# One ring of four slots for layer 0's first scan, a mask converted once, zero products and self-attention in row groups

## The edit

Layer 0's first scan uses the same four-slot ring as layer 1's, and keys (two chunks at a time) and values (eight tiles at a time) take slots of it. First loads are reordered over two queues. The mask is loaded once in full width, converted by GpSimd, and copied to its place in SBUF by 16 DMAs. Zero products (bf16 matmuls of zeros, 512 columns) are put behind the last fills of a first scan and into the small stages of layer 1. Self-attention multiplies per row group of 32 features, with the queries written out per head within a row group; banks change. Biases are added ahead of the wait for their operand.

```diff
-NWARM = 10
+NWARM = 8
...
+K2 = [tuple(range(c, min(c + 2, NC))) for c in range(2, NC, 2)]
+SCORE_AT, KEY_AT, VALUE_AT = ([], []), ([], []), ([], [])
+for _l in range(2):
+    _at = 0
+    for _f in range(NA // 2):
+        SCORE_AT[_l].extend((_at, _at + 1))
+        _at += 2
+        if _l == 0 and _f % 4 == 1 and len(KEY_AT[0]) < len(K2):
+            KEY_AT[0].append(_at)
+            _at += 1
+        if _f % (3 if _l else 4) == (1 if _l else 2) and len(VALUE_AT[_l]) < len(V8):
+            VALUE_AT[_l].append(_at)
+            _at += 1
+    while len(VALUE_AT[_l]) < len(V8):
+        VALUE_AT[_l].append(_at)
         _at += 1
...
+        def ring_bank(place):
+            return 2 * (place % 4)
...
+            sp.dma_start(mask_raw[:, 0, :], mask).then_inc(raw_in[0], 16)
+            sp.dma_start(mask_raw[:, 1, :], mask_cols).then_inc(raw_in[1], 16)
+
+            sp.wait_ge(mask_ready, 1)
+            for half in range(2):
+                for part in range(2):
+                    for j in range(NRG):
+                        sp.dma_start(mask_add[rg(j), half, part * MH:(part + 1) * MH],
+                                     mask_half[rg(2 * half + part), :]).then_inc(mask_spread, 16)
+            sp.wait_ge(mask_ready, 2)
+            sp.wait_ge(mask_spread, 16 * 4 * NRG)
             sp.dma_start(w12, f0w12).then_inc(w0_sem, 16)
...
+            nc.gpsimd.tensor_scalar(mask_half[:, :], mask_raw[:, 0, :], 0.0, MASKED, ALU.is_equal, ALU.mult).then_inc(mask_ready, 1)
+            pool.wait_ge(raw_in[1], 16)
+            nc.gpsimd.tensor_scalar(mask_t[:, :], mask_raw[:, 1, :], 0.0, MASKED, ALU.is_equal, ALU.mult).then_inc(mask_ready, 1)
...
+            def take_k2(g):
+                cs = K2[g]
+                a, b, bank = CHUNKS[cs[0]][0], CHUNKS[cs[-1]][1], ring_bank(KEY_AT[0][g])
+                act.wait_ge(k_ps, cs[-1] + 1)
+                nc.scalar.activation(kall[:, a:b].rearrange("p (b n) -> p b n", n=W), PS[:, bank:bank + len(cs), :],
+                                     ACT.Copy).then_inc(k_ready, len(cs))
...
-            convert_masks()
...
-                link(nc.vector.tensor_copy(qkT[:, :, :], PS[:, 2, 0:2 * L].rearrange("p (a l) -> p a l", a=2)))
-                half = [D, NP, L]
-                for a in range(2):
-                    nc.vector.tensor_tensor(out=kbd[:, NP * a:NP * (a + 1), :], in0=qkT[:, 1, None, :].to_broadcast(half),
-                                            in1=con["head"][:, NP * a:NP * (a + 1), None].to_broadcast(half),
-                                            op=ALU.mult).then_inc(kbd_ready, 1)
+                nc.vector.tensor_copy(sa_kT[:, :], PS[:, 7, L:2 * L]).then_inc(heads_ready, 1)
+                nc.vector.tensor_tensor(out=sa_qa[:, :, :], in0=PS[:, 7, None, 0:L].to_broadcast([128, HG, L]),
+                                        in1=con["hmask"][:, :, None].to_broadcast([128, HG, L]), op=ALU.mult).then_inc(heads_ready, 1)
...
+            def keep_busy(n, bank=6):
+                for _ in range(n):
+                    nc.tensor.matmul(PS[:, bank, :], zeros_b[:, 0:128], zeros_b[:, :], start=True, stop=True, skip_group_check=True)
...
+            def project_k2(g):
+                bank = ring_bank(KEY_AT[0][g])
+                ring_free(0, KEY_AT[0][g])
+                for n, c in enumerate(K2[g]):
+                    a, b = CHUNKS[c]
+                    for i, (lo, hi) in enumerate(CTX_PIECES):
+                        if lo == a:
+                            pe.wait_ge(ctx_in[i], 16)
+                    nc.tensor.matmul(PS[:, bank + n, :], mat["wk0"], ctx_all[:, a:b], start=True, stop=True).then_inc(k_ps, 1)
...
-            def pass_a():
-                pe.wait_ge(qa_ready, 1)
-                for c in range(NC):
-                    pe.wait_ge(k_ready, c + 1)
-                    fill_a(0, c, 0)
-                    if c + 1 < NC:
-                        project_k(0, c + 1)
-                    if c >= 1:
-                        fill_a(0, c, 1)
-                    project_v(0, c)
...
+            def pass_a(l):
+                pe.wait_ge(qa_ready, l + 1)
                 for f in range(NA // 2):
-                    if f == 1:
+                    c, p = (f + 1) // 2, (f + 1) % 2 if f else 0
+                    if l == 0:
+                        pe.wait_ge(k_ready, c + 1)
+                    elif f == 1:
 
                         pe.wait_ge(k_ready, 2 * NC)
-                    fill_a(1, (f + 1) // 2, (f + 1) % 2 if f else 0)
...
+                    fill_a(l, c, p)
+                    at = SCORE_AT[l][2 * f + 1] + 1
+                    if at in KEY_AT[l]:
+                        project_k2(KEY_AT[l].index(at))
+                        at += 1
+                    if at in VALUE_AT[l]:
+                        project_v8(l, VALUE_AT[l].index(at))
+
+
+            def between_scans(l):
+                bank = ring_bank(SCORE_AT[l][NA - 3])
+                for left in (2, 1, 0):
+                    pe.wait_ge(a_used, NA * (l + 1) - left)
+                    keep_busy(5, bank)
 
             def shift(l):
 
-                pe.wait_ge(v_ready, NC + len(V8) * l)
+                between_scans(l)
+                pe.wait_ge(v_ready, len(V8) * (l + 1))
                 pe.wait_ge(mpart_ready, l + 1)
...
+                elif n == 1:
+                    keep_busy(4)
+                else:
+                    keep_busy(8)
...
-                for a in range(2):
-                    pe.wait_ge(kbd_ready, 2 * s + a + 1)
-                    ins = nc.tensor.matmul(PS[L * a:L * (a + 1), 3, :], qkT[:, 0, :],
-                                           kbd[:, NP * a:NP * (a + 1), :].rearrange("p h l -> p (h l)"), start=True, stop=True)
+                pe.wait_ge(heads_ready, 2 * s + 2)
+                for u in range(2):
+                    for j in range(NRG):
+                        ins = nc.tensor.matmul(PS[:, j, L * u:L * (u + 1)], sa_qa[rg(j), 2 * u:2 * u + 2, :].rearrange("p a l -> p (a l)"),
+                                               sa_kT[rg(j), :], start=True, stop=True)
                 ins.then_inc(ss_ps, 1)
+                if s:
+                    keep_busy(6)
...
             warm_up()
+            first_k()
             pe.wait_ge(first_cons_sem, 16)
-            first_k()
             transposed_norm(0)
             queries(0)
-            pass_a()
+            project_k(0, 1)
+            pass_a(0)
```

More of the change, by code:

```diff
@@ L59 @@
 NOT_ASSIGNED = -1e30
[L64 to L70, removed]
+K2 = [tuple(range(c, min(c + 2, NC))) for c in range(2, NC, 2)]
[13 more added lines that the diff above has]
+        VALUE_AT[_l].append(_at)
         _at += 1
-assert len(V1_PLACE) == len(V8)
+assert len(KEY_AT[0]) == len(K2)
 def columns(widths):
@@ L163, in perceiver @@
         rope_b = sb("rope_b", [L, 2 * D])
[L164 to L167, removed]
+        sa_kT = sb("sa_kT", [D, L])
+        sa_qa = sb("sa_qa", [128, HG, L])
+        shifted = sb("shifted", [128, NP * L])
         sa_negm = sb("sa_negm", [128, NP])
@@ L223, in perceiver @@
         ao_biased = sem("ao_biased")
-        qk_ps, sv_ps, qk_ready, vbd_ready, qkT_ps, kbd_ready = (sem(n) for n in
-            ("qk_ps", "sv_ps", "qk_ready", "vbd_ready", "qkT_ps", "kbd_ready"))
+        qk_ps, sv_ps, qk_ready, vbd_ready, qkT_ps, heads_ready = (sem(n) for n in
+            ("qk_ps", "sv_ps", "qk_ready", "vbd_ready", "qkT_ps", "heads_ready"))
         ss_ps, shifted_ready, sp_ready, spT_ps, spT_ready, sa_pv = (sem(n) for n in
@@ L263, in _ @@
             sp.dma_start(b1[:, :, :].rearrange("p a n -> p (a n)"), b1_in).then_inc(b1_sem, 16)
[L266 to L275, removed]
+            sp.dma_start(mask_raw[:, 0, :], mask).then_inc(raw_in[0], 16)
[8 more added lines that the diff above has]
+            sp.wait_ge(mask_spread, 16 * 4 * NRG)
             sp.dma_start(w12, f0w12).then_inc(w0_sem, 16)
             sp.wait_ge(k_ps, 2 * NC)
-            sp.wait_ge(v_ps, NC + len(V8))
+            sp.wait_ge(v_ps, 2 * len(V8))
             sp.dma_start(w13s, f1w13).then_inc(w1_sem, 16)
@@ L362, in _ @@
             take_k(0, 0)
-            pass_a()
+            take_k(0, 1)
+            for g in range(len(K2)):
+                take_k2(g)
+                take_v8(0, g)
+            take_v8(0, len(V8) - 1)
             exps(0)
@@ L482, in mask_scores @@
                         op=ALU.add).then_inc(masked_ready, 1)
[L484 to L491, removed]
             def open_latents():
-                dve.wait_ge(mask_ready, 4)
+                dve.wait_ge(mask_spread, 16 * 4 * NRG)
                 link(nc.vector.tensor_reduce(out=mask_max[:, :], in_=mask_add[:, :, :], axis=AX.X, op=ALU.max))
@@ L542, in self_attention @@
                 dve.wait_ge(sv_ps, s + 1)
-                for j in range(2):
-                    ins = nc.vector.tensor_copy(vbd[L * j:L * (j + 1), :, j, 0:HD],
```

(84 more changed lines are left out.)

86 lines of the change are left out of this document (34 added, 52 removed).

## The computation

```python
x = x + _L0_xattn_ref(ctx_1024, _layernorm(x), ...)   # queries from x, keys and values from ctx
x = x + _L0_attn_ref(_layernorm(x), ...)              # with rotary positions
x = x + _L0_ffn_ref(_layernorm(x), ...)               # 8 experts, top 1
x = x + _L1_xattn_ref(_layernorm(x), ctx_1024, ctx_1024, mask, ...)
x = x + _L1_attn_ref(_layernorm(x), ...)
x = x + _L1_ffn_ref(_layernorm(x), ...)               # 16 experts, top 2, and 2 shared
# cross-attention, per head
score = jnp.einsum('bhqd,bhkd->bhqk', q, k) / jnp.sqrt(dh)
score = jnp.where(mask == 0, -1e9, score)             # layer 1 only; mask is 64 x 6272, int32
out = jnp.einsum('bhqk,bhkd->bhqd', jax.nn.softmax(score, axis=-1), v)
```

## Baseline

| what | value |
|---|---|
| time, median of 3 runs | 360.17 us (359.09 to 365.62) |
| the profiled execution's own time | 362.26 us |
| its span | 360.5 us |
| TensorE, VectorE, ScalarE busy | 83%, 67%, 39% of the span |
| GpSimd busy | 5.0 us |
| mean granted TensorE clock | 0.938 |
| row maxima, L449 | 96 reductions, 111.7 us, 1220 ns each |
| layer 0's second scan, 77.2 to 140.5 us | TensorE busy 56.73 us, clock 0.99 |
| "issue" pieces of the chain in that scan | 1.73 us at 91.17, 1.39 us at 98.53 |
| self-attention scores of layer 0, L943 | 1.60 us on the chain |
| mask to bf16, L488 | 4 operations, 7.1 us |

### One profiled run, no edit

One profiled execution on the slowest core, in us unless ns is written; L12 is line 12 of the kernel. 1 busy time (PEld: TensorE's weight loads), 2 busy tenths in 40 slices (PEclk: granted clock), 3 DMA queues, 4 the chain that ended last, 5 costly groups with the idle time before them and its releaser, 6 DMA issues.

```text
span 360.5 us, 8427 instructions
## 1 busy us (share of the span) xinstructions
PE 300.0 (83%) x3813; PEld 165.9 (46%) x3813; DVE 240.8 (67%) x322; ACT 139.6 (39%) x168; POOL 5.0 (1%) x12
## 2 busy tenths in 40 slices
PE   7988989759789998989988887658889889666796
PEld 4534433326466666335454444225556556433243
DVE  3599999971188001554489999967898898643544
ACT  1122222128668885332212111005877877400220
POOL 2000000000000000000000000000000000000000
PEclk9999999989999999899999999976999999955599
DMA  7994000029965000000000000980000000000000
GB/s 277 393 219 96 0 3 0 2 63 205 270 237 236 4 4 2 0 0 2 2 0 2 0 3 2 405 380 2 4 2 3 4 2 2 3 2 0 0 0 5
DMA packets 2837, 25.51 MB, mean 71 GB/s; under 512 B 497, under 2 KB 1009, under 8 KB 1394
## 3 DMA queue, kind: packets, MB, share of 16 engines
q1 hardware_dynamic: 2514, 24.72, 21.0%
q10 hardware_dynamic: 288, 0.26, 0.2%
HBM read 24.94 MB, written 0.03 MB: 69 GB/s over the span
## 4 chain that ended last, share of the span: by engine, by line
PE 52%; DVE 29%; ACT 10%; issue 9%; POOL 0%; POOLq 0%; DVEq 0%
DVE row_max L449 17%; PE PS L796 11%; PE PS L855 10%; ACT probs L347 9%; DVE b L478 7%; PE PS L850 4%; PE PS L872 4%; PE PS L771 3%; PE PS L744 3%; PE PS L1052 2%; PE PS L790 2%; PE PS L1071 1%; PE PS L1099 1%; PE PS L1006 1%; PE PS L985 1%
## 5 line engine op out<-in xcount | busy, mean ns | idle before, releaser
L449 DVE TENSOR_REDUCE row_max<-PS 128x2 f32<-128x1024 f32 x96 | 111.7, 1220 | 11.0 <-PE PS L796 9.7
L872 PE MATMUL PS<-probs,vall 128*9 128x64 f32 (+1 forms) x1568 | 59.8, 279 | 10.2 <-ACT probs L347 7.1
L478 DVE TENSOR_TENSOR b<-PS,mask_t 128x1024 f32<-128x1024 f32 (+1 forms) x50 | 57.9, 1199 | 12.1 <-PE PS L855 11.6
L347 ACT ACTIVATE probs<-b 128x1024 f32<-128x1024 f32 (+1 forms) x50 | 51.9, 1040 | 35.1 <-DVE b L478 33.3
L796 PE MATMUL PS<-kall,qa 32*128 32x512 f32 (+1 forms) x416 | 54.4, 599 | 8.2 <-DVE row_max L449 7.6
L872 PEld LDWEIGHTS PS<-probs,vall 128*9 128x9 f32 (+1 forms) x1568 | 36.9, 98 | 40.6 <-ACT probs L347 26.2
L347 ACT ACTIVATE probs<-PS 128x1024 f32<-128x1024 f32 (+1 forms) x50 | 47.5, 1004 | 20.0 <-PE PS L855 20.0
L855 PE MATMUL PS<-qa,kall 32*128 32x256 f32 x784 | 53.6, 391 | 0.0
L855 PEld LDWEIGHTS PS<-qa,kall 32*128 32x128 f32 x784 | 40.5, 194 | 3.4
L796 PEld LDWEIGHTS PS<-kall,qa 32*128 32x128 f32 x416 | 18.9, 191 | 23.5 <-DVE row_max L449 14.0
L744 PE MATMUL PS<-region,mats 128*128 128x512 f32 (+1 forms) x52 | 29.2, 659 | 0.0
(11 more groups left out here) (167 smaller groups left out, 211.6 us busy)
## 6 DMA issues: line engine op xcount, KB each, us to landing
region<-mask_in SPq DMA_DIRECT2D x16, 392.0 KB, 15.1
region<-f1w SPq DMA_DIRECT2D x1, 4608.0 KB, 13.5
region<-f0w SPq DMA_DIRECT2D x1, 4096.0 KB, 13.3
region<-f1w SPq DMA_DIRECT2D x1, 2304.0 KB, 18.6
region<-mask_cols SPq DMA_DIRECT2D x1, 1568.0 KB, 10.6
region<-ctx_t SPq DMA_DIRECT2D x1, 1536.0 KB, 10.0
region<-ctx_t SPq DMA_DIRECT2D x1, 1024.0 KB, 6.8
b<-b_in SPq DMA_DIRECT2D x1, 1024.0 KB, 13.9
```

What stands on the lines that cost most here:

```text
L347: nc.scalar.activation(probs[:, n % PRING, 0:2 * W].rearrange("p (b n) -> p b n", b=2)[:, :, 0:w], src, ACT.Exp, scale=SCALE).then_inc(p_r ...
L449: nc.vector.tensor_reduce(out=row_max[:, p, 2 * s:2 * s + 2, c], in_=PS[:, b:b + 2, :], axis=AX.X, op=ALU.max).then_inc(a_used, 1)
L478: nc.vector.tensor_tensor(out=open_scores[:, n % 2, 0:2 * w].rearrange("p (r a x) -> p r a x", r=2, a=HG), in0=PS[:, b:b + 2, 0:w].rearran ...
L872: ins = nc.tensor.matmul(PS[RG * g:RG * g + m, 6, W // 2 * s + ha * L:W // 2 * s + hb * L], vall[:, t * NV + (HG * j + ha) * (HD + 1):t * ...
```

## A guess before measuring

The prediction took most of the kernel to be bound by chains through VectorE, with gains at the edges. Its terms (start 2, zero products 3.5, self-attentions 2.7 and 1.7, tail 4, mask 1) summed to 15 us: 345 us, range 338 to 353.

## On the chip

New time over old: 0.9726, so faster.

| what | before | after |
|---|---|---|
| time, median of 4 runs | 359.75 us (359.09 to 365.62) | 350.21 us (347.78 to 350.48) |
| ratio of the times | | 0.9726, interval 0.9669 to 0.9783 |
| the profiled execution: time, span | 362.26 us, 360.5 us | 350.13 us, 348.3 us |
| mean granted clock of that execution | 0.938 | 0.975 |

The kernel is 2.7% faster, 9.5 us by the medians; the two profiled spans are 12.2 us apart, since the profiled execution of before was itself 2.5 us over its median.

A forecast was written before the change was run, and what follows sets the result against it.

The forecast's parts named there:

- the mask's term: Layer 0's second scan: of 3 us that TensorE stalls during the mask's fetch, 1 us gained; move to GpSimd off the path.
- the tail's clock: Layer 1's tail: of 16.5 us at clock 0.50, the upper level gives back 4 us in small matmuls and their neighbours.
- the two self-attentions: Narrower key product and shorter row-group matmuls save about 2.7 us in layer 1, and 1.7 in layer 0 at full clock.
- the start: Before the first full score fill: chunk 0's values no longer ahead, 1.7 us; shorter warm-up adds little; together 2 us.
- The zero products behind the first scans: They keep TensorE's upper level into second scans: two batches, one value group in layer 1, one batch in layer 0; 3.5 us.
- the way to a slower kernel: Clock stays low, zero products take twice as long and delay matmuls, ring costs 0.5 us per value group: 364 us; slower 0.02.
- the four-slot ring in layer 0's first scan: Layer 0's first scan: never letting VectorE wait saves 1 us, a value group behind a key group may cost it; 0 counted.
- The reason given, that VectorE has no room: Layer 0's first scan: VectorE busy 56.7 of 59.9 us, with 48 large reductions of about 1.22 us.
- The 1.7 us of the value group: Start of layer 0's first scan: chunk 0's values no longer ahead of the first full score fill, 1.7 us.

## Review

### Why the prediction was right, and which of its terms were not

The time was forecast at 345 us in a range of 338 to 353, faster by over 2% with 0.87; it is 350.21 us, 2.7% faster. The direction held. The gain is 9.5 us instead of 15, and it does not come from where most of it was expected. That it fell into the range is partly luck: the mask's term was sized too low, and those of the tail's clock, the two self-attentions and the start too high.

**The main cause of the gain is the mask.** Before, it came in loads of 32 rows to 32 partitions, half of them during layer 0's second scan, and TensorE stalled twice there, for 1.73 and 1.39 us, in the midst of groups whose operands were ready. With the old mask path put back into the changed kernel it took 353.9 us instead of 350.2; the new path alone, on the kernel before, took 357.3 us against 360.8. So 3.5 to 3.7 of the 9.5 us are the mask's by the medians (2.7 to 2.9 by the ratios to the kernel before on the same chip), the largest single part that whole times have shown. What stalls TensorE are the loads in pieces: with such loads added to the changed kernel and nothing converted, layer 0's second scan took 65.96 us instead of 60.33, with a stall of 3.15 us; with whole loads in the same place it kept 60.33 us on GpSimd's conversion and, in a single run, 60.80 us on VectorE's. Copies inside SBUF that filled the DMA engines as much did not stall it either. The traces show what goes with the stall: an instruction packet that comes at 80.4 us in the changed kernel comes after 84 us when the pieces are on the way, and falls into the stall, as one does in each of the five stalls of three runs. That TensorE waited for just this packet is inferred from the times. The Trainium skill says in "Runtime: NRT & Kernel Launch", section "Instruction fetch mechanics", that engines refill their instructions in 16 KiB blocks through a DMA queue of their own and that crossing a block is mostly hidden. The size agrees (30 packets and 0.49 MB in the profile of before). That it is hidden agrees with the scans without the pieces; with them up to 3.15 us stood open, if it is this wait. The prediction read these stalls from the chain, counted 1 us of 3, and called the mask's move off the path. That is the term it sized too low: it asked where the conversion stood, and not what the transfers hold up.

**The zero products behind the first scans did what was said.** They were put at 3.5 us. Without them the clock falls to 0.50 in both gaps, and the two second scans take 63.07 and 71.40 us instead of 60.33 and 69.17, 5.0 us together; by the whole time 2.1 us are shown. By the stages they are no smaller than the mask, and the order of these two is not settled by the whole times, which scatter by 2 us and more.

**The tail's clock is the step that failed.** The prediction said that at the upper level the small matmuls of layer 1's tail would give back 4 us, on top of 2.7 us from the row-group self-attention. In the profiled executions the tail, all that follows layer 1's second scan, took 45.2 us after 45.6: the clock did not rise while the zero products ran (0.50 from 304.5 to 313.8 us with TensorE busy for 9.0 of 9.3 us), each took 0.45 us instead of 0.22, and they stood ahead of matmuls whose operands were ready, by 0.9, 0.7 and 1.6 us at three places that the timeline shows. In six profiled executions of kernels that differ from the changed one elsewhere and have the same tail, the clock came back earlier, and the tail took 40.4 to 41.9 us. But without any zero products, at 0.50 up to the expert stage, it took 41.1 us and the kernel 349.2 us. So the gain of some 4 us that the tail mostly shows is there without the zero products, and the 4 us of the clock are not: the delay in order takes back what the clock earns. That delay had been named as the way to a slower kernel.

**The row groups of the self-attention were right in kind and sized too high.** Counted were 2.7 us in layer 1 and 1.7 in layer 0. From the copy of the keys to the row maximum it took 1.81 us instead of 3.68 in layer 1, without zero products and at 0.50 both times, and 1.69 instead of 2.78 in layer 0, at 1.00 both times: 1.9 and 1.1 us.

**The scan and the start.** No gain was counted for the four-slot ring in layer 0's first scan, and there is none: the scan took 60.83 us after 59.76. Four fills from one key group to the next take 10.10 us instead of 9.98; the time is lost behind a key group and, one fill later, a value group: from one maximum to the next it takes up to 1.94 us there, where it took at most 1.40 before. With the old scan in the changed kernel it took 349.5 us, no more than with the ring. The reason given, that VectorE has no room, was wrong all the same: where ten reductions stand in a row, in layer 1's scan, they take 11.41 us, 1.14 us each, since neighbours overlap, and 48 of them would fit into 55 us. The start, counted with 2 us, came 3.3 us earlier in the profiled executions, but no run shows that the change did it. The 1.7 us of the value group were read from an execution in which the matmuls of the start took twice as long as in another: with the mask's new path alone on the kernel before, the same group took 0.89 us, and the first large maximum came at 11.46 us, 0.2 us later than in the changed kernel (11.28).

**What is left open.** Executions of one and the same tail took 40.4 to 45.2 us, by where the clock stood at its lower level. Which of them a run gets is not under the kernel's control as far as these runs show, and differences of 2 us between medians of four runs are no finer than that. Layer 0's self-attention with the projection ahead of it fell from 12.95 to 10.66 us, but took 12.1 to 12.4 us in five other executions of the same code, in which the clock fell there as it did before (0.87). So 1.4 to 1.7 of these 2.3 us come and go with the clock, and what the row groups and the rest of the change are worth in the whole stage was not separated from it.

### What to carry to other kernels

A transfer that no engine waits for can still be on the path: look for pieces of the chain that wait for nothing, in the midst of a group with ready operands, and see what the DMA queues carry in that stretch. Bring a tensor of 128 partitions in one load, and copy it to its places inside SBUF, instead of fetching it in pieces of 32 rows during a stage dense in matmuls.

Fillers that keep TensorE's clock up pay where TensorE is about to start a long stage and would wait anyway. In a chain of small dependent steps they stand in order ahead of the next matmul, and with the clock low they cost twice their length; count the time from the operand's arrival to the matmul's start before keeping them.

A change of many parts should be taken apart by stages of the trace, since parts that cancel (a faster self-attention and the fillers in it) show as nothing in the time. A stage that hangs on the clock should be read from several executions: one trace of the tail said 45.2 us, six others 40.4 to 41.9.

### What the runs showed of the hardware

- Eight loads of 32 rows to 32 partitions and a load behind them moved 207 to 231 GB/s at a DMA share of 1.00 to 1.09, with 0.97 us for a packet of 12,544 bytes; whole loads of the mask to 128 partitions moved 329 GB/s, with 0.47 us for such a packet. The Trainium skill advises 128 partitions and at least 1 MiB per DMA in "DMA: Bandwidth & Descriptors", section "Rules for kernel authors"; these numbers agree.
- A stall of TensorE cost more than its length: behind one of 3.15 us the clock fell (0.70 from 85 to 90 us), and the stage grew by 5.6 us.
- The granted clock can be 0.50 while TensorE is busy: from 304.5 to 313.8 us, busy 9.0 of 9.3 us. In an execution of the same tail without the zero products behind the first scans it was 1.00 in that stretch (from 310 to 320 us there).
- GpSimd takes 10.8 us for a conversion (128 x 3136, int32 to bf16) for which VectorE takes 1.8 us; both times it was off the path.
